# Root and angle swap places on ScalarE in every other step, and the squares become one instruction

**Profile.** One profiled execution on the slowest core, in us unless ns is written; L12 is line 12 of the kernel. 1 busy time (PEld: TensorE's weight loads), 2 busy tenths in 40 slices (PEclk: granted clock), 3 DMA queues, 4 the chain that ended last, 5 costly groups with the idle time before them and its releaser, 6 DMA issues.

```text
span 1767.6 us, 24735 instructions
## 1 busy us (share of the span) xinstructions
PE 1680.5 (95%) x8237; PEld 851.3 (48%) x8237; DVE 1321.3 (75%) x1791; ACT 1280.8 (72%) x1763; POOL 1299.8 (74%) x1100
## 2 busy tenths in 40 slices
PE   5999999999998899999999999999999989999999
PEld 2444444345453455555555555555555544444444
DVE  7777777889988999777789999777779854444422
ACT  2588888878778899767778999777778972223431
POOL 2577777777778888878777888878778784436883
PEclk9999999999999999999999999999999999999999
DMA  4122222378863337677743347777632349984441
GB/s 144 48 96 84 95 96 93 128 258 293 275 211 112 114 126 250 243 251 272 256 136 126 126 135 246 243 270 259 228 121 87 117 153 353 342 284 136 141 133 66
DMA packets 224671, 315.87 MB, mean 179 GB/s; under 512 B 17648, under 2 KB 158496, under 8 KB 224544
## 3 DMA queue, kind: packets, MB, share of 16 engines
q1 hardware_dynamic: 224544, 314.28, 52.3%
HBM read 179.11 MB, written 134.74 MB: 178 GB/s over the span
## 4 chain that ended last, share of the span: by engine, by line
PE 70%; DVE 12%; ACT 9%; issue 6%; POOL 2%; DMA 0%; ACTq 0%; SPq 0%; DVEq 0%
PE psum L1147 23%; PE psum L1103 12%; PE psum L1092 12%; PE psum L1126 11%; PE psum L1171 7%; ACT L589 3%; PE psum L1114 2%; DVE trf L849 2%; ACT Z L564 2%; DVE pol L872 2%; DVE bst L690 1%; ACT pol L589 1%; DVE Z L843 1%; ACT sq L578 1%; DVE sq L861 1%
## 5 line engine op out<-in xcount | busy, mean ns | idle before, releaser
L1147 PE MATMUL psum<-conv_in,convw 128*128 128x512 f16 x2205 | 494.5, 379 | 5.4 <-POOL conv_in L415 3.1
L1103 PE MATMUL psum<-Grow,split 128*128 128x512 f16 x1536 | 363.1, 387 | 35.9 <-DVE Z L843 35.6
L1147 PEld LDWEIGHTS psum<-conv_in,convw 128*128 128x128 f16 x2205 | 212.4, 97 | 280.2 <-issue 34.6
L452 POOL TENSOR_TENSOR sq<-sq,pol 128x512 f32<-128x512 f32 x128 | 171.1, 1337 | 146.4 <-ACT sq L585 146.4
L1103 PEld LDWEIGHTS psum<-Grow,split 128*128 128x128 f16 x1536 | 150.2, 100 | 227.2 <-issue 67.1
L1126 PE MATMUL psum<-Gcol,Z 128*128 128x254 f16 (+1 forms) x2064 | 259.5, 273 | 0.2 <-issue 0.2
L1092 PE MATMUL psum<-arena,mixw 128*128 128x512 f32 x512 | 240.2, 596 | 11.9 <-issue 11.1
L843 DVE TENSOR_TENSOR Z<-psum,Z 128x1024 f16<-128x1024 f32 x128 | 156.2, 1220 | 119.7 <-ACT Z L564 119.6
L1114 PE MATMUL psum<-Gfull,Z 128*128 128x512 f16 x1008 | 226.0, 381 | 6.7 <-DVE trf L849 5.7
L1126 PEld LDWEIGHTS psum<-Gcol,Z 128*128 128x128 f16 x2064 | 201.4, 98 | 60.0 <-issue 28.3
L415 POOL TENSOR_TENSOR conv_in<-x1t,conv_in 128x520 f16<-128x520 f32 x147 | 198.7, 1379 | 30.6 <-ACT conv_in L602 30.6
(11 more groups left out here) (183 smaller groups left out, 2750.7 us busy)
## 6 DMA issues: line engine op xcount, KB each, us to landing
pol_dram<-pol SPq DMA_DIRECT2D x128, 512.0 KB, 2.9
arena<-pol_dram SPq DMA_DIRECT2D x128, 512.0 KB, 5.6
raw<-x SPq DMA_DIRECT2D x64, 512.0 KB, 4.3
arena<-x SPq DMA_DIRECT2D x128, 256.0 KB, 5.3
x_dram<-arena SPq DMA_DIRECT2D x256, 128.0 KB, 2.8
x1t<-x_dram SPq DMA_DIRECT2D x49, 640.0 KB, 5.0
out<-Gfull SPq DMA_DIRECT2D x196, 128.0 KB, 2.4
raw<-x_dram SPq DMA_DIRECT2D x10, 896.0 KB, 5.0
```

The lines of the kernel that those rows point to most:

```text
L452: G.tensor_tensor(sq[:, m % 2, 0], sq[:, m % 2, 1], pol[:, m % 4, :, 0, :], ALU.add).then_inc(S["d_done"], 1)
L1103: ins = T.matmul(psum[:, f, :], split[:, k, xt, f, c, kb, :], Grow[:, gt, kb].rearrange("p i r -> p (i r)"), start=(kb, xt, gt) == terms[0 ...
L1147: ins = T.matmul(psum[:, 5 + n, :], convw[:, b % 2, wt, (0, 2, 1)[n], kx, :], conv_in[:, k % 2, xt, blocks, 4 - kx:4 - kx + W], start=(kx, ...
```

**Starting point.**

| | before |
|---|---|
| median of 3 runs | 1770.87 us |
| profiled execution, its span | 1769.38 us, 1767.6 us |
| busy: PE, DVE, ACT, POOL | 95%, 75%, 72%, 74% |
| ACT_TABLE_LOAD at `angle` (L589) and at `root` (L584) | x127 and x126, mean 1283 ns |
| squares, L578 | x256, mean 623 ns |
| Sqrt L584, Abs L585; Arctan L589, Sign L590 (60 to 400 us) | mean 722, 613; 630, 613 ns |
| `signed_angle` L872, one of 128x512 | 0.68 us |
| busy of 100 us from 200 us on: PE, ACT, DVE | 94.55, 89.28, 78.99 us |
| busy of 700 us from 600 us on: PE, ACT, DVE | 692.97, 579.73, 583.93 us |

**Computes.**

```python
# x: (4, 32, 256, 256) float32; gn: group norm, 16 groups of 2 channels; alpha = 0.5
Y   = frft2d(gn(x), alpha, alpha)            # chirp-z fractional Fourier transform, complex
pol = concat([abs(Y), angle(Y) / pi], 1)     # 64 channels: magnitude and angle
x1  = x + einsum('oc,bchw->bohw', w, pol)    # 1x1 mix, w is (32, 64)
out = x1 + conv5x5(gn(x1), weight)           # reflect padding, 32 -> 32 channels
```

**Modification.** In odd steps `angle(n - 4)` moves from ahead of `rows_hi` to behind `root(n - 2)`; in even steps the order is as before. So an odd step ends its table work with Arctan and the next, even step begins with Arctan, and the even step ends with Sqrt, which the odd step begins with: one load a step in place of two. The two Square activations of 128x512 become one of 128x1024 that writes through a rearranged view.

```diff
             def squares(m):
                 act.wait_ge(S["y_free"], m + 1)
                 wait(act, "u_done", m - 1)
-                for i in range(2):
-                    ins = A.activation(sq[:, m % 2, i], trf[:, m % 4, :, i, :], ACT.Square)
-                ins.then_inc(S["sq_done"], 1)
+                A.activation(sq[:, m % 2].rearrange("p i j w -> p j i w"), trf[:, m % 4], ACT.Square).then_inc(S["sq_done"], 1)
...
-                if channel(n - 4):
+                root_first = n % 2 == 1
+                if channel(n - 4) and not root_first:
                     angle(n - 4)
                 if channel(n):
                     rows_hi(n)
                 if channel(n - 2):
                     root(n - 2)
+                if channel(n - 4) and root_first:
+                    angle(n - 4)
                 if channel(n - 1) and not wide(n - 1):
                     odd_part(n - 1)
```

**Forecast.** TensorE was taken as busy nearly throughout 600 to 1300 us, so the change could only add waits there, with a ring binding the wide steps. 1770.9 + 30 + 10 - 5 = 1806 us, taken as 1804, range 1782 to 1820.

**Outcome.** The kernel now needs 3.1% more time.

The changed kernel takes 1826.01 us (median of 4 runs, 1822.88 to 1826.44) against 1770.55 us (1768.82 to 1772.1): ratio 1.0313, 95% interval 1.0300 to 1.0327, so 3.1% slower. The profiled execution took 1822.88 us, with a span of 1821.1 us against 1767.6 us.

What follows compares the result with a forecast made beforehand.

Steps and rivals of the forecast that it cites:

- The second mix waits some 1.9 us: Odd steps with mix units: late angle delays signed_angle and add_mixed, TensorE waits; 16 steps of images 1 and 2, 30 us.
- Image 0 meets 8 such steps: Odd mix steps of image 0: a like reading gives 1.3 us of wait each, 10 us.
- The wide steps (0 to 38): Ring-bound steps: a pair goes from 16.83 to 16.7 us, nearly nothing; merged squares save perhaps 4 us; -5 in the sum.
- No change in steps without units: Steps without mix units behind the wide ones: the prediction's sum has no term for them.
- as some of the wait may be absorbed: Whole kernel: reason given for taking 1804 us where the sum gave 1806 us.
- The chain of that wait: Odd mix step: rows_hi from 907.95, then root, load, angle to 912.8; signed_angle and add_mixed end at 914.2.
- 127 loads, 163 us of ScalarE's time: ScalarE: about 127 table loads of 1.28 us go, 163 us of its time, which isn't what ends the span.
- The forecast's strongest other way: Wide steps' ring shortens to TensorE's own time, about 17 us gained, mix waits hidden: 1755 us; chance of faster 0.09.

**Why the prediction missed its size, point by point.**

The prediction said 1804 us with a range of 1782 to 1820, from a sum of 1806. The direction and the main mechanism were right, the time lay above the range: 1826.0 us, a loss of 55.5 us where 33 were forecast. The sum had -5 us for steps 0 to 38, +10 and +30 us for the steps with mix units, and nothing for the rest; the profiled executions show +5.3, +15.0, +32.4 and +2.4 us. The term that failed most is the first one.

- **Main cause of the measured loss: the angle runs late in odd steps, and VectorE's fixed order passes that on to TensorE.** Before, ScalarE ran the arctangent while TensorE still did the row transform. With root first, ScalarE idles for that time (1.81 us in an odd step with mix units), then runs `rows_hi`, root, table load and angle in a row. VectorE's `signed_angle` waits for it, and behind `signed_angle` stand `add_mixed`, which empties the mix's bank, and the copy out of PSUM. With the new order only, the squares as before, the kernel took 1825.1 us; with the new order everywhere but in the 24 odd steps that carry mix units it took 1787.0 us, so 39 of the 55 us lie in those. With the new order kept and only `signed_angle` moved behind `add_mixed` in those steps, it took 1790.9 us; with `signed_angle` behind the copy out of PSUM in all odd steps, 1756.2 us, and the whole loss was gone.
- **"The second mix waits some 1.9 us, and TensorE can't make it up; 16 odd steps of images 1 and 2, 30 us": right in its mechanism, a little high in its size.** The second mix started 8.83 us after the row transform's start in place of 7.16, an odd step took 15.40 us in place of 13.65, and the 16 odd steps grew by 26.5 us. The two stretches of 16 steps grew by 17.5 and 14.9 us, 32 us in all, because the first mix step of each image, an even one that the forecast left out, grew too: by 4.0 us for image 1, where TensorE waited 3.1 us before its second mix, and by 1.4 us for image 2. That the whole came near 30 us is in part luck. These first steps suffer from the late sign in the odd step ahead of them: they stayed long with `signed_angle` moved in the odd mix steps alone (18.91 us for image 1, 14.90 before the change) and came back with it behind the copy in all odd steps (14.42 us).
- **"Image 0 meets 8 such steps, 1.3 us each, 10 us": too small by 5 us.** The 16 steps 38 to 54 grew by 15.0 us. With the new order but two squares, so the same order of work, they grew by 10.9 us, 9.7 of them in the eight odd steps, as forecast. TensorE's waits before the mix were the same in both (20.8 and 21.1 us; 9.3 before the change), but its busy time for the same work was 153.9 us in the changed kernel and 149.4 us in the other, at a mean granted clock of 0.97 and 1.00:

```profile
365.00:545.00 180.00, 153.85 (x743) 83.77 (x742) 151.32 (x207) 110.59 (x170) 130.02 (x106) 0.97 0.71 241
```

```profile
365.80:541.80 176.00, 149.40 (x744) 82.70 (x743) 149.86 (x207) 111.86 (x186) 131.84 (x106) 1.00 0.72 247
```

So about 4 of the 5 us are a lower clock in that one profiled execution. Of the rest, the first mix step, which the forecast left out, gave 2.5 us, and the other even steps took 1.3 us off with the order alone.
- **"The wide steps (0 to 38): nearly nothing, and 5 us gained with the merged squares": the step that failed most.** These steps took 328.3 us in place of 323.0, so +5 for -5. I worked out one even and one odd step (6.9 and 9.8 us; a pair took 6.94 and 9.33) and gave the result to all 38, on the premise that they are alike. They are not: in every fourth pair VectorE's five instructions for the group norm's scale factors also stand behind the late sign and ahead of the copy, and TensorE's step took 10.61 us there in place of 9.03; eight steps in a row took 68.2 us in place of 67.7. Over steps 10 to 38 the mean was 8.64 us a step, 8.59 before. The first ten steps, which the estimate took to be like the rest, gave 4 of the 5 us: 3.0 in step 6, and 1.7 in step 1, where TensorE's granted clock was 0.50 for 3.4 us and 1.00 before the change. The squares' share was 2 us over the whole kernel, not 4 (1768.0 against 1770.1 us with that edit alone). With `signed_angle` moved behind the copy, steps 0 to 38 took 304.4 us, so what held them was the copy's place behind the sign.
- **"No change in steps without units" was assumed and not summed.** The 16 steps without mix behind those of image 1 took 2.6 us more; the others were within 0.5 us.
- **I took 2 us off "as some of the wait may be absorbed".** Of each wait 0.2 us was (1.7 us for 1.9), but the first mix step of image 1 gave that back. The chain of that wait starts from 905.17 + 2.75, which is 907.92 and not 907.95; that changes nothing.
- **"127 loads, 163 us of ScalarE's time": 120 loads, 154 us.** Most of the rest of ScalarE's 168 us is the squares (11.6 us with that edit alone). The Trainium skill says in "ScalarE: Activation LUTs", under "What ACT_TABLE_LOAD costs", that a switch of tables costs 1283 ns and about 1380 ns of drain besides. The trace agrees on the 1283 ns and shows no such drain here: in the odd step from 903 to 915 us of the kernel before, the activation ahead of the load ended at 906.15 us, the load ran from 906.17 for 1.28 us, and the arctangent started at 907.46. The Trainium skill's rule in "ScalarE: Activation LUTs", under "Table sets: the hidden batching unit", is to batch calls by table set. That is what the change does, and it holds for ScalarE's own time (1280.8 to 1113.0 us busy); here ScalarE's time wasn't what the end waited for, and the batching made one result late.
- **The forecast's strongest other way, that the wide steps shorten to TensorE's own time for some 17 us, was a real possibility with one more edit.** With the new order and `signed_angle` behind the copy in odd steps the kernel took 1756.2 us, steps 10 to 38 at 7.96 us in place of 8.59. The same move with the old order and its two loads took 1778.1 us, so with nothing on VectorE behind the late angle the new order is worth 22 us. Of these 8 lie in steps 10 to 38. Another 8 lie in image 0's mix steps, where TensorE's busy time for the same work was 157.2 us with the old order and 150.4 us with the new, at granted clocks of 0.94 and 0.98: most of that part is the clock, and what set it off was not isolated.

**What to carry to other kernels.**

When an order of work is changed on an engine that isn't the bottleneck, the saved busy time says little: ask which result comes later, which queue takes it in a fixed position, and what stands behind it there. Move the consumer in the same edit; here the change to one load a step cost 55 us, and with the consumer moved it gained 14, 2 of them from the merged squares. The move of the consumer alone, with two loads a step, cost 7.5 us (1778.1 against 1770.6 us). Price a stage by its mean over all of its steps, and look at even and odd, first and steady steps, and at steps that carry extra work, apart.

**What the runs showed of the hardware that was not expected.**

Behind its longest wait in the mix steps, TensorE also ran at a lower granted clock. In the changed kernel, in the first step that carries mix units of image 1, TensorE waited 3.10 us before the second mix, whose four matmuls then took 3.65 us, against 1.88 us for the same four in the odd step at 942 us. The timeline of both:

```profile
725.43 3.65 PE L1094 MATMUL psum<-arena,mixw 128*128 128x512 f32 x4 [3.10 <-issue]
...
942.03 1.88 PE L1094 MATMUL psum<-arena,mixw 128*128 128x512 f32 x4
```

The windows from 715 to 735 us (granted clock behind the busy times) put the granted clock at 0.76 in just that stretch, a mean of the levels 1.2 and 2.4 GHz, and at 1.00 on both sides:

```profile
715.00:722.00 7.00, 7.00 (x42) 4.32 (x41) 6.93 (x10) 4.48 (x6) 4.82 (x5) 1.00 0.84 272
722.00:729.00 7.00, 3.90 (x9) 1.44 (x7) 5.80 (x8) 5.38 (x9) 6.84 (x6) 0.76 0.74 269
729.00:735.00 6.00, 6.00 (x30) 2.64 (x29) 4.84 (x7) 0.78 (x1) 5.82 (x7) 1.00 0.45 132
```

The regular waits of 1.51 us in the odd steps did not do this: after one of them the mix took 1.95 us, and the granted clock stayed at 1.00. The length of the wait alone doesn't decide, though. In the kernel with the old order and `signed_angle` behind the copy, waits of 2.0 to 2.2 us before a mix were followed by a granted clock of 0.50 five times; in the changed kernel a wait of 2.68 us before a wide column transform left it at 1.00 (297 to 304 us). What does decide was not tested. Where the clock is low, other work pays as well: from 520.7 to 527.4 us of the changed kernel it was 0.50, and the row transform took 4.62 us in place of 2.75:

```profile
523.65 4.62 PE L1105 MATMUL psum<-Grow,split 128*128 128x512 f16 x12
```

Over the whole kernel TensorE's busy time grew by 3.6 us (1680.5 to 1684.1), so the clock is a small part of the loss.

Two activations of 128x512 in a row took 1.15 us together and one of 128x1024 took 1.06 us, so merging gives 0.09 us.
